# Two graph-attention layers on one core: input loads and PSUM banks in a new order, and the second projection with split operands

## The edit

Each operand of the second projection becomes two half-precision parts in the place of the single-precision tile: the ELU's result stays in `z`, ScalarE writes its high part and VectorE the low part, and `w2` is split once by VectorE, from a copy in `raw2`. Three products stand for one. The blocks of the second projection alternate between two PSUM banks in every body. The first four x tiles of a batch are loaded a body earlier (slots 14 to 19 of body i load those of batch i+2), and the first four adjacency tiles of batch i+1 in slots 20 to 23 of body i, not in slot 0. The residuals of the last two batches are loaded and biased in the last body, after slot 24, into the unused `raw1`, which also takes their results up to the store. In the last body the factors and the values of layer 2 are made in other slots, and `judge` and `decide` come later. `judge` looks at the ranges of `w2` and of the bias too.

```diff
-    L_JUDGE = 9
+    L_JUDGE = S1 + 2
+    L_X = (14, 16, 17, 19)
+    L_ADJ = (20, 21, 22, 23)
+    L_LAST_RESIDUALS = 24
-    L_GROW2_LAST = S1 + 6
+    L_GROW2_LAST = S1 + 5
+        hTs = hT[:].rearrange("p h n -> p (h n)").bitcast(F16).rearrange("p (h k n) -> p h k n", h=H, k=2)
+        w2s = w2[:].rearrange("p c v -> p (c v)").bitcast(F16).rearrange("p (c k v) -> p c k v", c=FC, k=2)
...
+            def y_tile(b, d):
+                if is_late(b):                       # the last two batches
+                    k = b - (B - 2)
+                    return raw1[:, d, k * D:(k + 1) * D]
+                return y[:, d % XR, :]
             def proj2_bank(i, n):
-                return xtr_ps if ends(i) and n % 2 == 1 else proj_ps
+                return xtr_ps if n % 2 == 1 else proj_ps
...
-                        if nxt and L == 0 and not first(i, 0):
-                            for s in range(AR):
-                                load_adj(i + 1, s, i)
+                        if not split and nxt and L == 0 and not first(i, 0):
                             for n in range(XR):
                                 load_x(i + 1, n, i)
+                        if split and L in L_X and i + 2 < B:
+                            load_x(i + 2, L_X.index(L), i)
+                        if nxt and L in L_ADJ and not first(i, 0):
+                            load_adj(i + 1, L_ADJ.index(L), i)
+                        if ends(i) and L == L_LAST_RESIDUALS:
+                            hold(sp, v1_ready, B * T)
+                            for k in range(2):
+                                for d in range(T):
+                                    load_late_residual(B - 2 + k, d)
...
                 def project2(i, n):
-                    if ends(i) and n >= 1:
+                    if n >= 2:
                         pe.wait_ge(v2_raw, i * T + n - 1)
-                    elif n >= 1:
-                        pe.wait_ge(v2_raw, i * T + n)
+                    elif has(i)[2] and n == 1:
+                        pe.wait_ge(xT_ready, (i + 2) * T)
...
-                        last = nc.tensor.matmul(proj2_bank(i, n)[:, 0:V2W], hT[:, c, n * P:(n + 1) * P], w2[:, c, :],
-                                                start=(c == 0), stop=(c == FC - 1))
+                        for k, (h_part, w_part) in enumerate(((0, 1), (0, 0), (1, 0))):
+                            last = nc.tensor.matmul(proj2_bank(i, n)[:, 0:V2W], hTs[:, c, h_part, block], w2s[:, c, w_part, :],
+                                                    start=(c == 0 and k == 0), stop=(c == FC - 1 and k == 2))
...
+                def high_part_h(i, g):               # ScalarE
+                    act.wait_ge(h_ready, i * GROUPS + g + 1)
+                    nc.scalar.mul(hTs[:, q, 0, part * GB * P:(part + 1) * GB * P], z[:], HSCALE).then_inc(h_high, 1)
...
                 def elu(i, g):                       # VectorE
+                    if split:
+                        nc.vector.scalar_tensor_tensor(out=z[:], in0=e[:], scalar=-1.0, in1=z[:],
+                                                       op0=ALU.add, op1=ALU.max).then_inc(h_ready, 1)
+                        return
...
+                def low_part_h(i, g):
+                    dve.wait_ge(h_high, i * GROUPS + g + 1)
+                    nc.vector.scalar_tensor_tensor(out=hTs[:, q, 1, cols], in0=z[:], scalar=HSCALE, in1=hTs[:, q, 0, cols],
+                                                   op0=ALU.mult, op1=ALU.subtract).then_inc(hT_ready, 1)
...
                 def fold2():
+                    if split:
+                        nc.vector.tensor_scalar(w2s[:, :, 0, :], w, W2SCALE, None, ALU.mult).then_inc(w2_high, 1)
+                        for k, op in enumerate((ALU.max, ALU.min)):
+                            nc.vector.tensor_reduce(parameters[:, k, 1:2], bias1[:], AX.X, op).then_inc(parameters_taken, 1)
+                            nc.vector.tensor_reduce(parameters[:, k, 2:3], w.rearrange("p c v -> p (c v)"), AX.X,
+                                                    op).then_inc(parameters_taken, 1)
+                        dve.wait_ge(w2_high, 1)
+                        nc.vector.scalar_tensor_tensor(out=w2s[:, :, 1, :], in0=w, scalar=W2SCALE, in1=w2s[:, :, 0, :],
+                                                       op0=ALU.mult, op1=ALU.subtract).then_inc(w2_high, 1)
```

More of the change, by code:

```diff
@@ L27 @@
 W1SCALE = 1024.0
+HSCALE = 128.0
+W2SCALE = 1024.0
 SPLIT_PARAMETER = 60.0
@@ L105, in build_gat @@
         xTs = xT[:].rearrange("p b c n -> p (b c n)").bitcast(F16).rearrange("p (b k c n) -> p b k c n", b=2, k=2, c=KC)
+        hTs = hT[:].rearrange("p h n -> p (h n)").bitcast(F16).rearrange("p (h k n) -> p h k n", h=H, k=2)
+        w2s = w2[:].rearrange("p c v -> p (c v)").bitcast(F16).rearrange("p (c k v) -> p c k v", c=FC, k=2)
+        w2_whole = raw2[:].rearrange("p t v -> p (t v)")[:, 3 * D:3 * D + FC * V2W].rearrange("p (c v) -> p c v", c=FC)
         w1_whole = hT[:].rearrange("p h n -> p (h n)")[:, 0:KC * (HF + NA)].rearrange("p (c n) -> p c n", c=KC)
@@ L148, in build_gat @@
         holds = sb("holds", [P, 1])
-        within = sb("within", [P, 9])
-        parameters = sb("parameters", [P, 3])
+        within = sb("within", [P, 13])
+        parameters = sb("parameters", [P, 2, 3])
+        x_most = sb("x_most", [P, 1])
         x_squares = sb("x_squares", [P, D], F16)
@@ L173, in one_pass @@
             w2_ready = sem("w2_ready")
+            w2_high = sem("w2_high")
+            h_high = sem("h_high")
+            h_ready = sem("h_ready")
+            parameters_taken = sem("parameters_taken")
+            parameters_turned = sem("parameters_turned")
             adj_loaded = [sem(f"adj_loaded{k}") for k in range(AR)]
@@ L176, in one_pass @@
             res_loaded = [sem(f"res_loaded{k}") for k in range(XR)]
+            late_loaded = [sem(f"late_loaded{k}") for k in range(2)]
             out_stored = [sem(f"out_stored{k}") for k in range(XR)]
@@ L198, in one_pass @@
             x_norms_ready = sem("x_norms_ready")
-            parameters_taken = sem("parameters_taken")
-            parameters_turned = sem("parameters_turned")
             proj2_done = sem("proj2_done")
@@ L245, in one_pass @@
             res_biased = sem("res_biased")
+            late_biased = sem("late_biased")
             rden2_ready = sem("rden2_ready")
@@ L263, in one_pass @@
             unit1 = 1.0 / (XSCALE * W1SCALE) if split else 1.0
+            unit2 = 1.0 / (HSCALE * W2SCALE) if split else 1.0
             def has(i):
@@ L281, in ends, with is_late @@
                 return isinstance(i, int) and i == B - 1
+            def is_late(b):
+                return isinstance(b, int) and b >= B - 2
+            def y_tile(b, d):
[3 more added lines that the diff above has]
+                return y[:, d % XR, :]
             def v2_buffers(i):
@@ L352, in load_x @@
                 def load_x(b, n, i):
-                    if not first(i, 0) or n >= XR:
+                    if not first(b, 1) or n >= XR:
                         hold(sp, xtr_done, b * T + n - XR + 1)
@@ L376, in load_residual, with load_late_residual @@
                     sp.dma_start(y[:, d % XR, :], x[b, d * P:(d + 1) * P, :]).then_inc(res_loaded[d % XR], 16)
+                def load_late_residual(b, d):
+                    sp.dma_start(y_tile(b, d), x[b, d * P:(d + 1) * P, :]).then_inc(late_loaded[b - (B - 2)], 16)
                 def store_y(b, d):
                     hold(sp, y_ready, b * T + d + 5)
-                    sp.dma_start(out[b, d * P:(d + 1) * P, :], y[:, d % XR, :]).then_inc(out_stored[d % XR], 16)
+                    sp.dma_start(out[b, d * P:(d + 1) * P, :], y_tile(b, d)).then_inc(out_stored[d % XR], 16)
                 def body(i, par):
@@ L406, in body @@
                                 load_G1(i + 1, q)
-                        if l2 and L in range(L_P2 + 3, L_P2 + 3 + XR):
+                        if ends(i) and L == L_GROW2_LAST:
+                            share_G2(B)
+                        if l2 and not is_late(i - 1) and L in range(L_P2 + 3, L_P2 + 3 + XR):
                             load_residual(i - 1, L - L_P2 - 3, i)
@@ L411, in body @@
                                 load_adj(i + 1, s, i)
-                        if ends(i) and L == L_GROW2_LAST + 1:
-                            share_G2(B)
                         d = L - S1 - 2
@@ L416, in body @@
                             store_y(i - 1, d)
-                            if d >= 1 and d - 1 + XR < T:
+                            if not is_late(i - 1) and d >= 1 and d - 1 + XR < T:
                                 load_residual(i - 1, d - 1 + XR, i)
@@ L438, in start @@
                         load_adj(0, s, -1)
-                    if split:
[L440 to L446, removed]
+                    for dst, src in (
+                        ((w2_whole if split else w2[:])[:, :, 0:D], W2.rearrange("(c p) n -> p c n", p=P)),
```

(105 more changed lines are left out.)

## What the kernel has to compute

```python
def gat_layer(x, mask, W, a_src, a_dst, bias, concat):
    xl = (x @ W).reshape(B, N, H, F)
    asrc = jnp.einsum('bnhf,hf->bnh', xl, a_src)
    adst = jnp.einsum('bnhf,hf->bnh', xl, a_dst)
    e = jax.nn.leaky_relu(asrc[:, :, None, :] + adst[:, None, :, :], 0.2)
    e = jnp.where(mask[..., None], e, -1e9)
    attn = jax.nn.softmax(e, axis=1)
    out = jnp.einsum('bsdh,bshf->bdhf', attn, xl)
    ...
mask = (adj > 0) | jnp.eye(N, dtype=bool)[None]
h = jax.nn.elu(gat_layer(x, mask, W1, att_src1, att_dst1, b1, concat=True))    # W1: 256 x 512
h = gat_layer(h, mask, W2, att_src2, att_dst2, b2, concat=False)               # W2: 512 x 256
return _layernorm(x + h)
```

## The kernel as it stood

| what | value |
|---|---|
| time, median of 3 | 931.26 us |
| profiled execution, its time and span | 932.68 us, 930.9 us |
| PE busy | 806.0 us (87%) |
| DVE busy | 716.3 us (77%) |
| ACT busy | 568.5 us (61%) |
| POOL busy | 176.9 us (19%) |
| granted TensorE clock, mean | 0.95 |
| chain that ended last, by engine | PE 48%, DVE 21%, issue 9%, ACT 8%, DMA 5%, POOL 5% |

### One profiled run, no edit

The page is one execution under the profiler, slowest core; times in us unless marked ns, Lnnn a source line. Parts: engine busy times, 40 slices in busy tenths (PEclk is TensorE's granted clock), DMA queues, the critical chain, the costliest instruction groups (busy, mean ns, idle before and its releaser), DMA issues.

```text
span 930.9 us, 24674 instructions
## 1 busy us (share of the span) xinstructions
PE 806.0 (87%) x9409; PEld 735.8 (79%) x9409; DVE 716.3 (77%) x1588; ACT 568.5 (61%) x1781; POOL 176.9 (19%) x263
## 2 busy tenths in 40 slices
PE   3479978999989997999979999799979999999491
PEld 2368957898878987898878988789878988988471
DVE  5797678798867988588967989579866988991471
ACT  2656775867558674777638775685738765653301
POOL 0000000102600053001611045010620027102333
PEclk9779989999989999999989999899999999999786
DMA  8231044204250325204151032403151041300211
GB/s 263 94 140 45 1 137 137 82 3 153 62 201 19 104 80 166 86 3 149 58 176 53 29 139 94 165 11 127 63 193 53 2 155 58 98 2 6 80 42 59
DMA packets 45583, 83.52 MB, mean 90 GB/s; under 512 B 5584, under 2 KB 31888, under 8 KB 45456
## 3 DMA queue, kind: packets, MB, share of 16 engines
q1 hardware_dynamic: 45456, 81.84, 26.4%
HBM read 73.27 MB, written 8.55 MB: 88 GB/s over the span
## 4 chain that ended last, share of the span: by engine, by line
PE 48%; DVE 21%; issue 9%; ACT 8%; DMA 5%; POOL 5%; SPq 2%; POOLq 0%; ACTq 0%; DVEq 0%
PE proj_ps L516 10%; PE acc L550 9%; PE acc L552 9%; PE acc L551 9%; DVE p L898 7%; DVE p L905 5%; DMA x_t<-in_x_dram 4%; PE proj_ps L492 4%; PE misc_ps L492 3%; POOL rstd L846 2%; PE xtr_ps L466 2%; PE htr_ps L500 2%; DVE hT L918 1%; POOL rstd L844 1%; PE acc L492 1%
## 5 line engine op out<-in xcount | busy, mean ns | idle before, releaser
L550 PE MATMUL acc<-v,p 128*128 128x129 f16 (+1 forms) x2560 | 514.2, 234 | 11.7 <-DVE p L898 10.8
L552 PE MATMUL acc<-v,p 128*128 128x129 f16 (+1 forms) x2560 | 513.6, 233 | 0.0
L551 PE MATMUL acc<-v,p 128*128 128x129 f16 (+1 forms) x2560 | 513.5, 233 | 0.0
L898 DVE SCALAR_TENSOR_TENSOR p<-G,ug,mask 128x1024 f32<-128x1024 f32 x256 | 327.1, 1279 | 1.2 <-DMA G<-g_rows 0.8
L550 PEld LDWEIGHTS acc<-v,p 128*128 128x128 f16 x2560 | 255.9, 100 | 21.5 <-issue 13.4
L551 PEld LDWEIGHTS acc<-v,p 128*128 128x128 f16 x2560 | 255.0, 100 | 15.3
L552 PEld LDWEIGHTS acc<-v,p 128*128 128x128 f16 x2560 | 253.5, 99 | 7.5
L853 POOL TENSOR_TENSOR y<-y,bias 128x256 f32<-128x256 f32 x64 | 58.3, 915 | 389.2 <-DMA y<-in_x_dram 386.0
L652 ACT ACTIVATE z<-acc,rden 128x128 f32<-128x128 f32 x256 | 90.9, 366 | 60.8 <-DVE rden L910 59.1
L516 PE MATMUL proj_ps<-w,hT 128*128 128x258 f32 x480 | 118.5, 390 | 10.0 <-ACT raw L773 6.7
L516 PEld LDWEIGHTS proj_ps<-w,hT 128*128 128x128 f32 x480 | 88.1, 193 | 26.2 <-ACT raw L773 8.1
(11 more groups left out here) (114 smaller groups left out, 1024.5 us busy)
## 6 DMA issues: line engine op xcount, KB each, us to landing
adj<-in_adj_dram SPq DMA_DIRECT2D x64, 512.0 KB, 5.6
G<-g_rows SPq DMA_DIRECT2D x40, 512.0 KB, 4.3
x_t<-in_x_dram SPq DMA_DIRECT2D x64, 128.0 KB, 6.0
y<-in_x_dram SPq DMA_DIRECT2D x64, 128.0 KB, 2.2
out_dram<-y SPq DMA_DIRECT2D x64, 128.0 KB, 1.7
hT<-in_L_gnn_W_dram SPq DMA_DIRECT2D x2, 256.0 KB, 2.9
w<-in_L_gnn_W_dram SPq DMA_DIRECT2D x1, 512.0 KB, 8.2
p<-in_L_gnn_att_src_dram SPq DMA_DIRECT2D x1, 256.0 KB, 4.6
```

The source lines that it names most:

```text
L550: nc.tensor.matmul(dst, p_hi, v_lo, start=(s == 0), stop=False)
L551: nc.tensor.matmul(dst, p_hi, v_hi, start=False, stop=False)
L552: return nc.tensor.matmul(dst, p_lo, v_hi, start=False, stop=(s == T - 1))
L898: nc.vector.scalar_tensor_tensor(out=p[:, (par + u) % 2, s, :], in0=G1[:, u % 2, :], scalar=ug1[:, par, 0, s * H + u:s * H + u + 1], in1=m ...
```

## Forecast, written ahead of the run

TensorE was taken as the nearly always busy engine, VectorE close behind. From 931 us, minus 62 for TensorE's products and x waits, plus 25 lost to VectorE, minus 15 at the end: 879 us, range 858 to 904 us.

## Measured

Slower: a run takes 1.1% more time than it did.

The changed kernel took 942.08 us, the one before 931.75 us beside it (medians of four runs each): a ratio of 1.0107, 95% interval 1.0072 to 1.0143.

A forecast was written before the change was run, and what follows sets the result against it.

The forecast's parts named there:

- TensorE's gain on a block of the second projection, 1.74 to about 1.36 us: Second projection on TensorE: twelve half-precision products replace eight single-precision pieces, saving 0.38 us for each of 64 blocks, 24 us.
- The wait for the x tiles goes with the earlier loads: TensorE's waits for x tiles, 37.7 us over the kernel, should go with x loaded a batch ahead.
- 25 of 62 us are lost to VectorE: In each batch VectorE becomes almost full and its weights make TensorE wait, losing 25 us of the 62 us gain.
- The low part at 0.59 us an instruction, 38 us in all: New VectorE work for the low parts: 64 instructions like the present 0.59 us one that writes hT, 38 us.
- forecast as 5: VectorE's making of the parts of W2, once in the kernel: some 5 us.
- The end gains 15 us: Last batch, between second projection and first weights: early-loaded residuals and a later judgement take away about 15 us.
- The slower way that was named: VectorE already limits every batch, x wait hides its work; 43 us new work on path, 959 us; chance of slower 0.05.

## Review

### Why the prediction was wrong

The forecast was 879 us; the kernel took 942.08 us, 1.1% more than before. The main cause is the low part of `h`: the second projection's operands in two parts put 64 more instructions of 0.68 us on VectorE, and TensorE must wait for their results. With the second projection back in single precision and all else changed, the kernel took 890.59 us against 933.05 us for the kernel before beside it; with VectorE's low part alone left out, 908.80 us.

- *TensorE's gain on a block of the second projection, 1.74 to about 1.36 us.* The size was right: a block takes 1.32 us. The use was not. In a middle body (one pass through the 40 slots) TensorE's busy time hardly fell, 96.63 us in single precision and 96.25 us in halves on the same loads, where eight blocks should have taken off 3.4 us. In that body the clock was granted at 1.2 GHz for 3.4 us, an estimated 1.7 us of lost work, after two short waits, of 1.74 us for VectorE and 0.46 us for ScalarE; besides, the trace of the single-precision body lacks some nine matmuls. In the body before it the clock fell after the wait for the low part, and the first block took 2.40 us. The middle body took 105.90 us in place of 100.30 us.
- *The wait for the x tiles goes with the earlier loads.* Right for six of the seven waits. The seventh, 10.3 of the 37.7 us, is at the start and stays, though the forecast counted it. The others were worth more than their length: with the second projection in single precision, bodies 2 to 6 took 501.8 us instead of 536.6 us, 35 us less for 24.9 us of waiting. Around each of the waits in these bodies the kernel before had its clock granted at 1.2 GHz (0.50 or 0.51) for 3.4 to 6.8 us; with the second projection in single precision and the rest of the change kept, the clock was 1.00 throughout the same bodies.
- *25 of 62 us are lost to VectorE.* This is the step that failed. It set VectorE's work against the length of the body, an estimated 95 us of 112, and let the rest be lost only when the engine was full. VectorE was busy for 86.94 of 107.70 us before and 92.32 of 105.90 us after, so in a middle body it was never full, and the gain went all the same. Its work comes in program order between weights that TensorE needs: in one hand-over ScalarE's exponential stood ready at 441.12 us, VectorE took up the ELU at 442.72 us, and, after ScalarE's high part and one more weights instruction, had the low part at 445.42 us. TensorE stood for 2.48 us. The rest of the change, with the second projection in single precision, took bodies 0 to 6 from 728.6 to 691.9 us, and 56 blocks shorter by 0.42 us should have taken off an estimated 24 us more; the bodies took 742.3 us. So an estimated 74 us were lost there and not 25. Without the low part the bodies took 710.8 us.
- *The low part at 0.59 us an instruction, 38 us in all.* It takes 0.68 us, 44 us in all; 0.59 us was the piece of the present instruction that lay on the chain.
- *What of the split is VectorE's work, and what the hand-over.* With the split the kernel is 10 us slower than before, with the second projection in single precision 42 us faster: the split costs 52 us. Leaving out the low part alone takes 35 us of that back. Freeing ScalarE from its wait for VectorE, 89.1 us in the trace, with all instructions kept, leaves the kernel 0.7% over the one before (939.19 us), where the whole change is 1.1% over it; the intervals of the two ratios overlap, so no gain is shown. Whether the low part costs by VectorE's time or as the last step that TensorE waits for was not separated: leaving it out shortens both. Of the 18 us that stay without the low part, body 0 holds 7.3 us, in which W2 is split and its ranges taken once (4.66 us on VectorE, forecast as 5), layer 1 of the last body 3.3 us, and the middle bodies about 2 us each; what makes up those 2 us was not taken apart.
- *The end gains 15 us.* The end did gain 13.8 us. The price just before it was put at nothing: layer 1 of the last body took 59.2 us instead of 49.0 us. There VectorE bounds the kernel, and GpSimd's 16 early bias adds slow it: without them that stage took 52.8 us and the kernel 934.94 us, 0.3% over the kernel before. So the early residuals and the new order of the last batch gave about half of what was put down for them.
- *The slower way that was named*: VectorE is the limit in every body already, the wait for x hides its work, and all of the new work lies on the path, at 959 us and a chance of 0.05. It came nearest, but only half of it holds. The new work does lie on the path: the split costs 52 us on the new loads. VectorE was not the limit before: with the loads changed and single precision kept, a middle body fell from 107.70 to 100.30 us, with TensorE busy for 96.63 us of it. The hiding is shown for the new work: the split alone added 36 us to the kernel before, in which TensorE still waits for x; body 1, without that wait, lost as much to the split with the old loads as with the new (5.9 and 6.2 us), and bodies 2 to 6, with it, lost 19.7 us with the old loads and 33.0 us with the new.

### What to carry to other kernels

An engine's busy share does not tell how much work it can take: look at when its results are taken up, and price new work on an engine that feeds the bottleneck at its full length, until a trace shows that it hides. When a change joins a removal of a wait with a shift of work to another engine, the wait that goes may be the very room in which that work would have hidden, so the two are priced together and timed apart. Work on GpSimd is not free when VectorE is the limit beside it and the instructions of both read two SBUF tiles.

### What was not expected of the hardware

VectorE slows beside GpSimd: with GpSimd adding two SBUF tiles, a weights instruction of VectorE with two SBUF inputs took 1.66 us in place of 1.26 us, one on 256 columns 0.94 in place of 0.47 us, while a reciprocal that reads PSUM stayed at 0.15 us. GpSimd's add itself took up to 1.71 us. The Trainium skill, page "SBUF — State Buffer", section "Who interferes with whom", says that a VectorE instruction with two SBUF inputs contends with a GpSimd instruction that reads SBUF, and that one with at most one SBUF input, outside the two-port modes, does not; by that rule, the trace agrees.

A short wait can cost more than its length. After TensorE had stood for 2.48 us, products of 257 columns started 0.21 us apart, at 1.2 GHz, until 449.2 us, and 0.11 us apart, at 2.4 GHz, from 449.36 us on. It does not always do so: at the same place in the next body the wait was 2.46 us, and the clock stayed at 2.4 GHz, while early in that body (from 486.8 us, for 3.4 us) it had been at 1.2 GHz after waits of 1.74 and 0.46 us. The length of these waits alone does not tell which of them lowers the clock.
